# Context projection of a cross-attention kernel: groups of 512 rows without overlap, and the first group tile by tile

### What is the reference?

```python
def _L0_xattn_ref(state, context, Wq, bq, Wk, bk, Wv, bv, Wo, bo, ln_gamma, ln_beta):
    B, S, _ = state.shape                        # state (32, 512, 512), context (32, 77, 512)
    xs = layernorm(state, ln_gamma, ln_beta)
    xc = layernorm(context, ln_gamma, ln_beta)
    q = split_heads(xs @ Wq + bq)                # 16 heads of 64
    k = split_heads(xc @ Wk + bk)
    v = split_heads(xc @ Wv + bv)
    scores = jnp.einsum('bhqd,bhkd->bhqk', q, k) * scale
    attn = jax.nn.softmax(scores, axis=-1)
    o = jnp.einsum('bhqk,bhkd->bhqd', attn, v)
    o = o.transpose(0, 2, 1, 3).reshape(B, S, N_HEADS * D_ATT)
    return o @ Wo + bo + state
```

### What does the change do?

Groups stand 512 rows apart, and the last has 416 rows: its keys stream 416 columns, its last tile loads and stores 32 rows. In the first group the loads of tiles and value weights take turns, and tile 0 goes through statistics, normalising, transposing and splitting alone, then tile 1, then tiles 2 and 3. ScalarE rounds all eight early weight chunks, VectorE makes the residuals of all value chunks, GpSimd those of two key chunks. TensorE runs 14 transposes of the identity into an unused bank behind the first tile's transposes. It then takes value tiles 0, 1 and 2, then the keys, then value tile 3; three of the four transposed tiles of group 1 come together behind that. The diff, cut to its core:

```diff
-    STEP = (ROWS - GROUP) // (GROUPS - 1)
-    assert STEP * (GROUPS - 1) + GROUP == ROWS and STEP <= GROUP
     RT = GROUP // P
+    LAST = ROWS - GROUP * (GROUPS - 1)
+    TAIL = LAST - P * (RT - 1)
+    assert 0 < TAIL <= P
...
-        SPLIT_POOL = [1, 3, DC + 1, DC + 3]
+        WARM = 14
+        ROUND_ACT = list(range(EARLY))
+        SPLIT_POOL = [DC + 1, DC + 3]
...
-            def load_context(row, t):
-                sp.dma_start(c_n[:, t, :], ctx_rows[bass.ds(row, P), :]).then_inc(ctx_loaded[t], 16)
+            def load_context(row, t, n=P):
+                sp.dma_start(c_n[0:n, t, :], ctx_rows[bass.ds(row, n), :]).then_inc(ctx_loaded[t], 16)
...
             load_context(0, 0)
-            for dst, src in ((gam, g["gamma"]), (bet, g["beta"]), (bq_c, bq), (bk_c, bk)):
+            load_weight(0)
+            for dst, src in ((gam, g["gamma"]), (bet, g["beta"])):
                 sp.dma_start(dst[:, :], src).then_inc(consts_loaded, 16)
-            for t in range(1, RT):
-                load_context(t * P, t)
-            for n in range(EARLY):
+            load_weight(1)
+            load_context(P, 1)
+            load_weight(2)
+            load_weight(3)
+            load_context(2 * P, 2)
+            load_context(3 * P, 3)
+            for dst, src in ((bq_c, bq), (bk_c, bk)):
+                sp.dma_start(dst[:, :], src).then_inc(biases_loaded, 16)
+            for n in range(DC, EARLY - 2):
                 load_weight(n)
...
-                if not last:
-                    next_rows = [offset(sp, r * STEP + STEP + t * P) for t in range(RT)]
-                    for t in range(RT):
-                        sp.wait_ge(c_transposed, RT * r + t + 1)
-                        load_context(next_rows[t], t)
+                next_rows = [offset(sp, r * GROUP + GROUP + t * P) for t in range(RT)]
+                for t in range(RT):
+                    sp.wait_ge(c_transposed, RT * r + t + 1)
+                    load_context(next_rows[t], t, TAIL if last and t == RT - 1 else P)
...
+            for n in range(EARLY - 2, EARLY):
+                load_weight(n)
             group(0, True, False)
-            with sp.Fori(1, GROUPS - 1) as r:
+            with sp.Fori(1, GROUPS - 2) as r:
                 group(r, False, False)
+            group(GROUPS - 2, False, True)
...
-            def rstd_of(r):
...
+            def rstd_of(r, tiles):
+
+                done = RT * r + tiles[-1] + 1
+                part, n = slice(tiles[0], tiles[-1] + 1), len(tiles)
+                pool.wait_ge(c_aggregated, done)
+                pool.tensor_tensor(var_eps[:, part], mv[:, part, 1], eps_c[:, 0:n], ALU.add).then_inc(c_var_eps, n)
+                pool.wait_ge(c_var_eps, done)
+                pool.tensor_tensor(rstd[:, part], var_eps[:, part], minus_half[:, 0:n], ALU.pow).then_inc(c_rstd_done, n)
+
+            rstd_of(0, [0])
+            rstd_of(0, [1])
+            rstd_of(0, [2, 3])
...
-            dve.wait_ge(consts_loaded, 64)
-            nc.vector.tensor_scalar(bk_8[:, :], bk_c[:, :], K_SCALE, None, ALU.mult).then_inc(bk_scaled, 1)
-            statistics(0)
-            normalise(0)
-            weight_low(0)
-            round_weight(3)
-            round_weight(2)
-            split_context(0, 0)
-            weight_low(2)
-            for t in range(1, RT):
-                split_context(0, t)
-            for n in range(DC, EARLY, 2):
-                weight_low(n)
-            dve.wait_ge(bv_loaded, 16)
...
+            statistics(0, [0])
+            normalise(0, [0])
+            weight_low(0)
+            split_context(0, 0)
+            weight_low(1)
+            statistics(0, [1])
+            weight_low(2)
+            normalise(0, [1])
+            weight_low(3)
+            split_context(0, 1)
+            statistics(0, [2, 3])
+            dve.wait_ge(biases_loaded, 32)
+            nc.vector.tensor_scalar(bk_8[:, :], bk_c[:, :], K_SCALE, None, ALU.mult).then_inc(bk_scaled, 1)
+            normalise(0, [2, 3])
+            weight_low(DC)
+            dve.wait_ge(bv_loaded, 16)
+            add_bias(0, 0, True)
+            split_context(0, 2)
+            split_context(0, 3)
+            weight_low(DC + 2)
+            add_bias(0, 1, True)
+
             def group(r, first, last):
-                add_bias(r, 0, first)
+                if not first:
+                    add_bias(r, 0, first)
...
                 if first:
+                    add_bias(r, 2, first)
                     for m in range(PAIRS):
                         round_weight(EARLY + m)
                         weight_low(EARLY + m)
                 for t in range(RT):
+                    if first and t == RT - 1:
+                        add_bias(r, t, first)
...
-            def store_values(r, rows, t):
+            def store_values(r, rows, t, n=P):
                 act.wait_ge(v_ready, 2 * RT * r + 2 * t + 2)
-                act.dma_start(v_dram[bass.ds(rows[t], P), :], v_st[:, t % 2, :]).then_inc(v_stored[t % 2], 16)
+                act.dma_start(v_dram[bass.ds(rows[t], n), :], v_st[0:n, t % 2, :]).then_inc(v_stored[t % 2], 16)
...
             round_weight(0)
-            round_weight(1)
-            act.wait_ge(consts_loaded, 64)
+            act.wait_ge(consts_loaded, 32)
+            evacuate_transposed(0, 0)
+            for n in range(1, DC):
+                round_weight(n)
+            evacuate_transposed(0, 1)
+            round_weight(DC)
+            round_weight(DC + 1)
+            evacuate_transposed(0, 2)
+            evacuate_transposed(0, 3)
             act.wait_ge(bk_scaled, 1)
-            for t in range(RT):
-                evacuate_transposed(0, t)
-            for n in range(DC, EARLY):
-                round_weight(n)
 
             def group(r, first, last):
-                rows = [offset(act, r * STEP + t * P) for t in range(RT)]
-                if not first:
-
-                    act.wait_ge(v_stored[1], 16 * (RT // 2) * r)
+                rows = [offset(act, r * GROUP + t * P) for t in range(RT)]
                 store_values(r, rows, 0)
+                if first:
+                    for n in range(DC + 2, EARLY):
+                        round_weight(n)
+                    store_values(r, rows, 1)
...
-                    nc.scalar.activation(k_st[:, m % 2, :], ps_k[m % 2][:, :], ACT.Identity,
+                    n = LAST if last else GROUP
...
-                    act.dma_start(k_dram[m, :, bass.ds(rows[0], GROUP)], k_st[:, m % 2, :]).then_inc(k_stored[m % 2], 16)
+                    act.dma_start(k_dram[m, :, bass.ds(rows[0], n)], k_st[:, m % 2, 0:n]).then_inc(k_stored[m % 2], 16)
+                if first:
+                    store_values(r, rows, 2)
                 for t in range(RT):
                     if not last:
                         evacuate_transposed(r + 1, t)
-                    if t < RT - 1:
-                        store_values(r, rows, t + 1)
+                    if t < RT - 1 and not first:
+                        store_values(r, rows, t + 1, TAIL if last and t == RT - 2 else P)
+                if first:
+                    store_values(r, rows, RT - 1)
...
-                        mm = three_passes(nc, ps_k[m % 2][:, :], (wk_s[:, 0, c, cols], wk_s[:, 1, c, cols]),
-                                          (c_s[:, 0, c, :], c_s[:, 1, c, :]), c == 0, c == DC - 1)
+                        mm = three_passes(nc, ps_k[m % 2][:, 0:n], (wk_s[:, 0, c, cols], wk_s[:, 1, c, cols]),
+                                          (c_s[:, 0, c, 0:n], c_s[:, 1, c, 0:n]), c == 0, c == DC - 1)
...
+            def first_values():
+
+                for c in range(DC):
+                    if c == DC - 1:
+                        transpose_tile(0, 1, True)
+                    pe.wait_ge(c_split, 1)
+                    pe.wait_ge(*split(c))
+                    for n in range(2):
+                        cols = slice(n * HALF, (n + 1) * HALF)
+                        mm = three_passes(nc, ps_v[0][n][:, :], (c_s[:, 0, c, 0:P], c_s[:, 1, c, 0:P]),
+                                          (wv_s[:, 0, c, cols], wv_s[:, 1, c, cols]), c == 0, c == DC - 1)
+                        if c == DC - 1:
+                            mm.then_inc(v_projected, 1)
 
...
-                    if t == 0:
-                        pe.wait_ge(c_split, RT * r + 1)
+                    if t == 0 or first:
+                        pe.wait_ge(c_split, RT * r + t + 1)
                     for c in range(DC):
-                        if first and t == 0 and n == 0:
-                            pe.wait_ge(*split(c))
...
             pe.wait_ge(consts_made, 4)
-            for t in range(RT):
-                transpose_tile(0, t, True)
-
-            def group(r, first, last):
-
-                project_values(r, 0, first)
-                project_keys(r, first)
+            transpose_tile(0, 0, True)
+            for _ in range(WARM):
```

(67 more changed lines are left out.)

### Where does the old version spend its time?

How to read it: one execution, slowest core, us unless ns; L and a number is a source line. 1 busy time by engine, 2 the same in 40 slices (tenths; PEclk the granted TensorE clock), 3 DMA queues, 4 the chain that set the end, 5 groups by cost and what they waited for, 6 DMA issues and landing times.

```text
span 2171.3 us, 58659 instructions
## 1 busy us (share of the span) xinstructions
PE 2117.1 (98%) x21536; PEld 1799.5 (83%) x21536; DVE 1283.0 (59%) x2727; ACT 1028.9 (47%) x4735; POOL 685.8 (32%) x793
## 2 busy tenths in 40 slices
PE   6999879999999999999999999999999999999998
PEld 5888668888888888888888888888888888888886
DVE  7333356566666666666666666666666666666642
ACT  3222145555555555455455555455555545554551
POOL 2000123333333333333333333333333333333331
PEclk9999989999999999999999999999999999999999
DMA  7333323334443334334333344443343343343421
GB/s 248 121 112 130 106 70 83 97 93 102 106 106 99 98 99 103 93 98 106 84 100 102 87 101 106 106 101 98 99 103 95 94 106 90 93 106 89 100 59 54
DMA packets 187220, 219.61 MB, mean 101 GB/s; under 512 B 51632, under 2 KB 115120, under 8 KB 187184
## 3 DMA queue, kind: packets, MB, share of 16 engines
q1 hardware_dynamic: 178544, 198.13, 35.9%
q10 hardware_dynamic: 8640, 20.98, 2.5%
HBM read 132.00 MB, written 54.53 MB: 86 GB/s over the span
## 4 chain that ended last, share of the span: by engine, by line
PE 85%; DVE 1%; SPq 0%; ACT 0%; issue 0%; DMA 0%; POOL 0%; ACTq 0%; DVEq 0%; POOLq 0%
PE bank L38 22%; PE bank L40 21%; PE bank L39 21%; PE bank L956 12%; PE bank L976 9%; SPq L652 0%; ACT prob L895 0%; DMA x_in<-in_x 0%; DVE o_s L801 0%; DVE x_stats L129 0%; POOL prob L718 0%; DVE x_in L757 0%; DMA x_n<-x_in 0%; POOL x_rstd L147 0%; DVE neg_max L779 0%
## 5 line engine op out<-in xcount | busy, mean ns | idle before, releaser
L718 POOL TENSOR_TENSOR prob<-prob,recip 128x308 f32<-128x308 f32 x512 | 385.6, 764 | 1136.0 <-DVE recip L794 1136.0
L895 ACT ACTIVATE prob<-bank,neg_max 128x77 f32<-128x77 f32 x2048 | 633.8, 338 | 194.6 <-DVE neg_max L779 194.5
L882 ACT ACTIVATE q_s<-bank,bq_c 128x512 f32<-128x512 f32 x256 | 176.0, 688 | 713.5 <-PE bank L40 684.3
L895 ACT ACTIVATION_READ_ACCUMULATOR prob<-bank,neg_max 128x1 f32 x2048 | 444.3, 217 | 0.0
L779 DVE TENSOR_REDUCE neg_max<-bank 128x4 f32<-128x308 f32 x512 | 238.1, 476 | 312.9 <-PE bank L956 304.4
L38 PE MATMUL bank<-wo_s,o_s 128*128 128x512 f32 x1024 | 420.9, 411 | 1.4 <-DVE o_s L801 1.4
L38 PE MATMUL bank<-x_s,wq_s 128*128 128x512 f32 x1024 | 409.3, 400 | 7.3 <-POOL x_s L168 7.0
L39 PE MATMUL bank<-x_s,wq_s 128*128 128x512 f32 x1024 | 401.1, 392 | 0.0
L40 PE MATMUL bank<-x_s,wq_s 128*128 128x512 f32 x1024 | 400.3, 391 | 0.0
L40 PE MATMUL bank<-wo_s,o_s 128*128 128x512 f32 x1024 | 400.2, 391 | 0.0
L39 PE MATMUL bank<-wo_s,o_s 128*128 128x512 f32 x1024 | 398.9, 390 | 0.0
(11 more groups left out here) (79 smaller groups left out, 1950.3 us busy)
## 6 DMA issues: line engine op xcount, KB each, us to landing
v_r<-v_scratch SPq DMA_DIRECT2D x128, 256.0 KB
x_bo<-in_x SPq DMA_DIRECT2D x32, 1024.0 KB, 5.8
out<-o_out SPq DMA_DIRECT2D x128, 256.0 KB, 2.1
x_in<-in_x SPq DMA_DIRECT2D x124, 256.0 KB, 4.2
x_n<-x_in SPq DMA_DIRECT2D x496, 64.0 KB, 2.1
v_scratch<-v_st ACTq DMA_DIRECT2D x20, 512.0 KB, 3.8
k_scratch<-k_st ACTq DMA_DIRECT2D x40, 256.0 KB, 2.0
k_in<-k_scratch SPq DMA_DIRECT2D x32, 308.0 KB, 3.2
```

The costliest lines, as they stand in the source:

```text
L718: pool.tensor_tensor(pr, pr, rc[:, :, None].to_broadcast([P, 4, KEYS]), ALU.mult).then_inc(probs_ready, 1)
L882: nc.scalar.activation(q_s[:, p % 2, :].rearrange("d (t q i) -> d q t i", t=QT, q=QUADS), ps_proj[p % 2][:, :].rearrange("d (q t i) -> d q ...
L895: last = nc.scalar.activation(prob[:, p % 2, t, a, 0:KEYS], ps_s[h][:, n * KEYS:(n + 1) * KEYS], ACT.Exp, bias=neg_max[:, p % 2, t, a:a + ...
```

### How long did it take before?

| what | value |
|---|---|
| median time | 2174.33 us |
| profiled execution, its own time | 2173.24 us |
| span of its trace | 2171.3 us |
| TensorE matmul, busy | 2117.1 us (98%) |
| VectorE, busy | 1283.0 us (59%) |
| ScalarE, busy | 1028.9 us (47%) |
| GpSimd, busy | 685.8 us (32%) |
| DMA, mean | 101 GB/s |

### Faster or slower?

New time over old: 0.9942, so faster.

The changed kernel takes 2161.89 us (median of four runs, 2160.43 to 2163.53); the kernel before, run beside it, 2174.8 us (2173.8 to 2176.68). The ratio is 0.9942, with a 95% interval of 0.993 to 0.9954: 12.9 us faster, between 10.0 and 15.2 us by the interval.

What follows compares the result with a forecast made beforehand. TensorE was taken to bound the context stage from first to last value product. From 2174.3 us, 5 us for the first group's earlier end and 4 us for the last group's keys gave 2165 us, range 2160 to 2169.5.

Steps and rivals of the forecast that it cites:

- The last group: Last group's keys: 96 products of about 0.22 us stream 416 columns for 512, saving about 4 us.
- The seam between the two stages: Behind the last value product: TensorE's next product waits 2.66 us for the x split, so both gains reach the end.
- The start of the first value product: First group: tile 0 goes through alone, weights loaded right behind it; first value product at about 11 us, 9 us earlier.
- What would be given back: First group: not all of the 9 us earlier start is kept; its end comes about 5 us earlier.
- VectorE's late residuals of chunks 2 and 3: First group, tile 0: VectorE makes all four value residuals itself, in turn with the tiles, so these chunks come late; unpriced.
- some 3 us of idle time ahead of value tile 2: First group: tile 2 is transposed only after value tile 1, then evacuated and split while TensorE idles some 3 us.
- slow products behind idle time: TensorE, after idle time: products run slowly; the first three took 1.45 us, against 0.22 us each later.
- the first group's gain: End of the first group, the last tile transpose for group 1: about 5 us earlier.
- The filler transposes: First group, TensorE: they help only at the very start, since products run slowly after later idle time; no separate size.
- the way to the other side: First-group waits and slow products eat the early start wholly, bunched transposes add 5 us: 2176 us; slower given 0.02.
- three transposed tiles in a row: Steady groups, in the case for a slower kernel: the bunched transposes of group 1 add 5 us.

Runs made afterwards that it cites:

- another run with the same first group: The kernel before with only the groups 512 rows apart and the last group of 416 rows, first group as before: 2168.77 us, ratio 0.9979.

### Why was the prediction right, and what it undersized?

The change was forecast at 2165 us, in a range of 2160 to 2169.5 us, and measured 2161.89 us: inside the range, 3 us faster than the centre.

**What made the kernel faster** is two gains that add up and both reach the end. The last group's keys stream 416 columns instead of 512. That shortens the last group by 3.86 us in the trace; with that part alone the kernel before took 2168.77 us instead of 2173.29 us (4.5 us), and with the 512 columns put back the changed kernel's last group took 3.87 us more.

The first group ends earlier, since TensorE starts its products 10.1 us earlier and has value tiles to run while tiles 2 and 3 are still being normalised and split. With the 512 columns put back, so that of the two gains only this one is left, the kernel took 2164.47 us, 8.8 us less (5.4 to 11.5 us) than the kernel before. In the traces the first group ends at 63.32 us or, in a second execution, at 64.95 us, against 69.81 us before: 6.5 or 4.9 us. The trace of the kernel before is a good case of its first group: in another run with the same first group it ended at 71.37 us, because the load of one tile came late and all four were normalised together, which makes the gain 6.4 to 8.1 us. How often that happens is not shown, so the difference between the 8.8 us and the traces is in part open.

**The last group, forecast at 4 us.** Right, in size as well: 96 products (matmuls) with 96 columns less each, 3.86 us.

**The seam between the two stages.** The forecast said that the first query product waits for the x split, which comes behind the last value product, so what is gained ahead of it is kept. The 2.66 us wait for GpSimd is there before and after, to the hundredth, and the first query product came 10.37 us earlier.

**The start of the first value product, forecast at about 11 us.** Measured 10.03 us, against 20.16 us before. The weight had landed at 4.99 us instead of 9.83 us. With the old order of loads and all else as changed it landed at 9.14 us, the first product came at 12.84 us, and the kernel took 4.4 us more.

**What would be given back.** The forecast gave back about 4 of 9 us: to VectorE's late residuals of chunks 2 and 3, to some 3 us of idle time ahead of value tile 2, and to slow products behind idle time. The wait ahead of tile 2 measured 2.69 us, as said, and the residuals cost two waits of 0.5 us in all. The forecast did not count a wait of 0.81 us for tile 1's split, nor one of 1.25 us ahead of a transposed tile of group 1. On the other side it did not count what the kernel before lost behind its own first product: 1.4 us of waits for GpSimd's residuals of the key weights, and about 1.9 us in slow products (nine took 3.93 us, where nine later ones take 2.04 us). Omissions on both sides partly cancel, so that the 4 came near is partly luck. The slow products behind tile 2's wait came in two of the three traces that have the changed first group, at a granted clock of 0.50 where it was 1.00 in the third, and cost 1.4 to 1.6 us. In the changed kernel's first trace 3.6 us of 10.1 us were given back, in its second 5.5 us of 10.4 us, so the first group's gain is 6.5 us or 4.9 us by these traces, and 8.8 us by the run with that gain alone, where 5 us was forecast: this is the term that was undersized. Of the first trace's excess, 1.1 us is the earlier start and the rest the smaller loss. A further 1.5 us between the seam and the end of the traces is within what that unchanged stretch does from trace to trace.

**The filler transposes.** The forecast said that they help only at the very start. Without them the first products ran at 0.43 us each until about 15 us, and tile 2's transposes started at 25.41 us instead of 23.66 to 23.78 us. So they gain 1.6 to 1.8 us there. Behind tile 2's wait they were no protection: the clock fell with them in two of three traces, and not in the trace without them.

**The forecast missed what carries the first group's gain.** It spoke of the early start and listed the waits as losses from it, and gave the order of TensorE's work no price. With value tile 0 followed at once by the keys, as before, and all else as changed, the first product still started at 10.07 us, but TensorE waited 6.14 us and 3.32 us for tiles 2 and 3, ran on at a granted clock of 0.50, and started group 1 at 71.28 us: 1.5 us later than the kernel before. The whole kernel then took 2168.07 us, about the 2168.77 us of the last group's change alone. With the old order the early start brought nothing here; with the value tiles put ahead of the keys the first group ended 6.3 to 8.0 us earlier than that. The early loads matter as well: with their old order the kernel took 4.4 us more.

**The forecast of the way to the other side.** It feared that the waits between value tiles would eat the early start and that three transposed tiles in a row would cost 5 us, 2176 us in all (its own terms, 2174.3 + 5 - 4, make 2175.3). The bunched transposes cost one wait of 1.25 us, and the steady groups lost nothing: in the first trace they are 6.5 us ahead at their start and at their end.

### What carries over to other kernels?

An earlier start on the busiest engine is kept only as far as that engine has work whose inputs are ready; look for the next item in its queue, and when its last input comes, before counting the start as gained. Here the keys needed all four tiles, each value tile needed one, and taking the products with fewer inputs first was worth 6 to 8 us at the first group's end. Read such a gain at landmarks that the change leaves alone, such as the first product of the next group, and from more than one trace: here one landmark moved by 1.6 us between executions of the same code, before and after the change, and the total by about 3 us (2160.4 to 2163.5 us), nearly as much as the smaller of the two gains. A run of each part alone is the check on both.

### What did the runs show of the hardware that was not expected?

The same wait, 2.67 to 2.69 us with nothing on TensorE, let its granted clock fall to 0.50 (1.2 of 2.4 GHz) in one execution of the changed kernel and left it at 1.00 in another; the price was 1.6 us. Where it fell, the products behind the wait first ran fast, and were slow only from about 28.4 us on. The first products of the execution in which it fell were slow too, in spite of the filler: 1.45 us for three, against 0.80 us in the other. In four traces with the filler right ahead of the first product the start was fast in three, so it is likely and not certain. In the run with 512 columns for the last keys, whose first group has the same code, the clock behind tile 2's wait fell as well, and the products were slow at once, from 27.50 us.

The Trainium skill, in "TensorE: Matmul & The Clock Gate", section "Part 1: The HAM clock gate (the "warmup" mystery)", says that the default state is throttled and that activity releases the throttle. The traces agree: the first products of the kernel before ran at 0.43 us each from 20.16 us, those behind the filler at 0.23 us in the first trace. The same section calls the number of slow matmuls at the start variable from run to run. The traces agree: the first three products took 0.80 us in one execution of the changed kernel and 1.45 us in the other.

The column of the granted clock does not show the slow start. In the stretch from 22 to 23 us of the kernel before it reads 1.00 while the products there are 0.43 us apart; later, as at 29 to 31 us of the execution in which it fell, it follows the products. At the start of a span the distance between matmuls is the better witness.
